# A decoder layer on eight cores: the first query group as a unit of its own, the last out-projection split, unread products before the last turns, one head norm on GpSimd

**Profile.** The page is one execution under the profiler, slowest core; times in us unless marked ns, Lnnn a source line. Parts: engine busy times, 40 slices in busy tenths (PEclk is TensorE's granted clock), DMA queues, the critical chain, the costliest instruction groups (busy, mean ns, idle before and its releaser), DMA issues.

```text
span 507.4 us, 8609 instructions; the slowest of 8 cores (501.3 to 507.4 us)
## 1 busy us (share of the span) xinstructions
PE 382.5 (75%) x2502; PEld 215.9 (43%) x2502; DVE 435.2 (86%) x950; ACT 317.8 (63%) x792; POOL 239.7 (47%) x313
## 2 busy tenths in 40 slices
PE   0888999979899876877968675885558670938965
PEld 0334544644445555445445543443443440715423
DVE  3715676579999999999999999999998999999471
ACT  1125654475847876999899599865355871728221
POOL 2143416121642346456475546662844963348501
PEclk9998899989999996677989669798978985878997
DMA  6997485513225152523405343001021100020010
GB/s 183 326 340 246 152 258 185 180 42 87 66 65 137 40 179 56 176 96 125 166 3 150 120 141 110 1 1 42 1 63 51 34 21 1 1 63 0 23 42 22
DMA packets 22735, 50.69 MB, mean 100 GB/s; under 512 B 5024, under 2 KB 12704, under 8 KB 18848
## 3 DMA queue, kind: packets, MB, share of 16 engines
q1 hardware_dynamic: 22688, 50.13, 31.5%
HBM read 38.82 MB, written 3.15 MB: 83 GB/s over the span
## 4 chain that ended last, share of the span: by engine, by line
DVE 42%; PE 30%; issue 11%; POOL 6%; ACT 4%; DMA 3%; SPq 2%; DVEq 1%; POOLq 0%; ACTq 0%
DVE wa L1242 19%; DVE top L1235 16%; PE bank L875 14%; POOL wa L1673 2%; PE bank L827 2%; DVE snb L1419 2%; PE bank L887 2%; PE bank L775 2%; PE bank L907 2%; SPq L663 2%; DMA cq_stack<-part 1%; DMA wa<-in_wa 1%; PE bank L795 1%; PE bank L942 1%; PE bank L880 1%
## 5 line engine op out<-in xcount | busy, mean ns | idle before, releaser
L1242 DVE MATCH_REPLACE8 wa<-top,wa 128x512 f32<-128x512 f32 x224 | 149.6, 675 | 0.0
L1235 DVE MAX8 top<-wa 128x8 f32<-128x512 f32 x224 | 142.9, 679 | 0.0
L1112 ACT ACTIVATE PT<-bank 128x512 f32<-128x512 f32 (+3 forms) x128 | 66.8, 527 | 6.2 <-PE bank L775 6.0
L1673 POOL TENSOR_TENSOR wa<-wa 128x512 f32<-128x512 f32 x54 | 67.8, 1276 | 2.9 <-ACT wa L1141 2.9
L875 PE MATMUL bank<-wa,xT 128*128 128x512 f32 x96 | 50.8, 670 | 5.1 <-DVE wa L1450 4.4
L847 PE MATMUL bank<-ck_stack,cq_stack 128*128 128x512 f32 x64 | 35.7, 560 | 22.6 <-DMA cq_stack<-part 16.7
L942 PE MATMUL bank<-mlp,late 128*128 128x512 fp8e4 x128 | 35.7, 434 | 18.5 <-DVE late L1382 8.0
L1141 ACT ACTIVATE wa<-wa,cnb 128x512 f32<-128x512 f32 x56 | 40.6, 744 | 12.7 <-DVE wa L1242 8.3
L775 PE MATMUL bank<-ident,wa 128*128 128x128 f32 x224 | 41.7, 321 | 7.9 <-ACT PT L1112 7.9
L1656 POOL TENSOR_SCALAR stage<-stage,winv 128x512 f32<-128x512 f32 x48 | 32.3, 692 | 21.0 <-DMA stage<-in_mlp 20.6
L1133 ACT ACTIVATE sP<-sP,snb 128x128 f32<-128x128 f32 (+3 forms) x64 | 35.8, 565 | 8.4 <-DVE snb L1419 8.3
(11 more groups left out here) (168 smaller groups left out, 787.6 us busy)
## 6 DMA issues: line engine op xcount, KB each, us to landing
stage<-in_mlp SPq DMA_DIRECT2D x24, 1024.0 KB, 6.1
ck_stack<-part SPq DMA_DIRECT2D x64, 64.0 KB, 2.0
wa<-in_wa SPq DMA_DIRECT2D x4, 768.0 KB, 10.3
cq_stack<-part SPq DMA_DIRECT2D x48, 48.0 KB, 2.0
late<-x_rows SPq DMA_DIRECT2D x8, 256.0 KB, 2.8
late<-in_x SPq DMA_DIRECT2D x4, 256.0 KB, 10.6
mlp<-in_ctx_t SPq DMA_DIRECT2D x1, 1024.0 KB, 9.8
mlp<-in_wck SPq DMA_DIRECT2D x1, 1024.0 KB, 11.6
```

The source lines that it names most:

```text
L1112: act.activation(PT[C.turned_into(label)][:, 0:n], turned_ps[C.bank_of(label)][:, 0:n], ACT.Copy, scale=1.0 / REPLACED if which == "cross" ...
L1235: dve.max(top8[:, c % 2, j, r, :], src).then_inc(topk, step("topk", (c, r, "max", j)))
L1242: dve.match_replace(cW(c, j), top8[:, c % 2, j, r, :], src, REPLACED).then_inc(topk, step("topk", (c, r, "replace", j)))
L1673: pool.tensor_tensor(cS(m, j), cS(m, j), cW(m, j), ALU.mult).then_inc(cprob, step("cprob", (m, j)))
```

**Starting point.**

| what | value |
|---|---|
| time, median of 3 runs | 508.7 us (508.62 to 509.43) |
| the profiled execution | 509.18 us, span 507.4 us on its slowest core (501.3 to 507.4 us over the cores), mean granted clock 0.871 |
| busy: PE, DVE, ACT, POOL | 382.5, 435.2, 317.8, 239.7 us |
| DVE busy in 80 to 100, 100 to 120 us | 14.76 and 15.75 of 20 us |
| DVE busy in 120 to 200, 200 to 347 us | 80.00 of 80, 146.86 of 147 us |
| DVE busy in 347 to 387, 387 to 450 us | 38.39 of 40, 62.56 of 63 us |
| DVE busy in 470 to 507.4 us | 16.29 of 37.4 us |
| granted clock in 200 to 347, 450 to 470, 470 to 507.4 us | 0.80, 0.76, 0.91 of full speed |

**Reference program.**

```python
# self attention: 16 heads of 32
q, k, v = split(layernorm(x) @ W_attn + b_attn)
q, k = layernorm(q, q_gamma, q_beta), layernorm(k, k_gamma, k_beta)     # over a head's 32 values
attn = softmax(where(causal, q @ k.T * 32 ** -0.5, lowest))
x = x + (attn @ v) @ W_proj + b_proj
# cross attention against ctx (512 rows)
Q, K, V = layernorm(x) @ Wq.T + bq, ctx @ Wk.T + bk, ctx @ Wv.T + bv
scores = Q @ K.T / sqrt(32)
top, at = top_k(scores, 32)
x = x + (softmax(top) @ V[at]) @ Wo.T + bo
# MLP: weights to {-1, 0, 1} / scale, rows to 8 bits by their largest value
h = silu(bitlinear(layernorm(x), w_gate)) * bitlinear(layernorm(x), w_up)
x = x + bitlinear(h, w_down)
```

**Patch.** It has these parts:

- The unit `cross_qT` of tile 0 is split: `first_q` makes the queries of group 0, and ScalarE reads and stacks them as soon as that is done; the other three groups follow as `cross_qT`.
- The chunks 0 to 2 of the last out-projection (`cross_out` of tile 3), which stood at the start of slot 24, are split: chunks 0 and 1 go ahead of the seventh item of slot 23, chunk 2 behind the row scales in slot 24.
- `keep_clock` puts 16 products of 512 columns that nobody reads behind the last `up` product, into the bank that the first `hT` turn takes next.
- The head norm of tile 3 goes from VectorE to GpSimd.
- On VectorE the last unit's probabilities of heads 2 and 3 follow their own last replacement, and `stack_rows`, the MLP and the row sums stand at other places among the searches. On GpSimd `inner_quant` and `feed_ln` trade places, as does `top_sum` of head 2 with a later step on ScalarE.
- The tables of projections, weight loads and feeds have other slots and cells.

```diff
@@ -39,6 +39,8 @@
 EARLY = 2
+WARM = 16
+ON_POOL = 3
@@ -48,10 +50,10 @@
-FEED = (-5, -3, 2, 5)
+FEED = (-5, -3, 2, 4)
-W_ABS_AT = (-3, -1, 1, 2, 2, 3, 3, 4, 4, 5, 5, 5)
+W_ABS_AT = (-3, -3, 1, 2, 2, 3, 3, 4, 4, 5, 5, 5)
@@ -169,16 +171,16 @@
 PROJECTIONS = (
-    (-3, 0, "self_qk", 0, 0), (-3, 0, "self_qk", 0, 1), (-3, 3, "self_v", 0),
-    (-1, 0, "self_qk", 1, 0), (-1, 4, "cross_kT", 0), (-1, 5, "self_kT", 0),
-    (-1, 5, "self_qT", 0), (0, 0, "self_qk", 1, 1), (1, 7, "self_v", 1),
-    (3, 1, "self_qT", 1), (3, 3, "self_kT", 1), (3, 4, "self_qk", 2, 0),
-    (4, 0, "self_qk", 2, 1), (4, 7, "self_v", 2), (5, 4, "cross_v", 2),
+    (-3, 0, "self_qk", 0, 0), (-3, 0, "self_qk", 0, 1), (-3, 5, "self_v", 0),
+    (-1, 3, "cross_kT", 0), (-1, 4, "self_qT", 0), (-1, 5, "self_kT", 0),
+    (-1, 7, "self_qk", 1, 1), (0, 0, "self_qk", 1, 0), (1, 7, "self_v", 1),
+    (3, 1, "self_kT", 1), (3, 3, "self_qT", 1), (3, 3, "self_qk", 2, 0),
+    (3, 7, "self_qk", 2, 1), (4, 7, "self_v", 2), (5, 6, "cross_v", 2),
     (6, 4, "cross_kT", 1), (6, 5, "self_kT", 2), (7, 0, "self_qT", 2),
-    (7, 0, "self_qk", 3, 0), (7, 1, "self_qk", 3, 1), (7, 4, "cross_kT", 2),
-    (8, 0, "cross_v", 0), (8, 4, "cross_v", 1), (8, 4, "cross_kT", 3),
-    (8, 4, "self_v", 3), (8, 5, "cross_v", 3), (9, 7, "self_qT", 3),
-    (10, 1, "self_kT", 3),
+    (7, 0, "self_qk", 3, 1), (7, 1, "self_qk", 3, 0), (7, 4, "cross_kT", 2),
+    (7, 6, "cross_v", 1), (8, 0, "cross_v", 0), (8, 3, "cross_kT", 3),
+    (8, 4, "self_v", 3), (8, 6, "cross_v", 3), (9, 7, "self_qT", 3),
+    (11, 1, "self_kT", 3),
@@ -195,7 +197,7 @@
     if cross_q_tile(s) is not None:
-        u[2].append(("cross_qT", cross_q_tile(s)))
+        u[2].extend([("first_q", 0)] * (cross_q_tile(s) == 0) + [("cross_qT", cross_q_tile(s))])
@@ -205,7 +207,7 @@
         u[0 if x2_tile(s) == NT - 1 else 7].append(("x2T", x2_tile(s)))
-    for early, cell in ((True, 2), (False, 5)):
+    for early, cell in ((True, 2), (False, 6)):
@@ -244,7 +246,7 @@
 ACT_READS = {"hT": 1, "x2T": 1, "gate": 2, "up": 1, "self_qk": 2, "self_v": 1, "cross_v": 1,
-             "self_kT": 1, "cross_kT": 2, "self_qT": 1, "cross_qT": 2, "feed": 1}
+             "self_kT": 1, "cross_kT": 2, "self_qT": 1, "cross_qT": 2, "first_q": 2, "feed": 1}
@@ -907,6 +909,13 @@
+                    def keep_clock():
+
+                        freed(pe, ("hT", NT - 1, 0))
+                        for k in range(WARM):
+                            pe.matmul(shared_ps[C.bank[("hT", NT - 1, 0)]][:], x2T[:, (NT - 1) % 2, k % NC, :], wuT[:, k % NC, 0:512],
+                                      start=True, stop=True)
@@ -955,11 +964,11 @@
                                 mm = down_part(u[1], n)
-                        elif kind == "cross_qT":
+                        elif kind in ("first_q", "cross_qT"):
                                 pe.wait_ge(wcq_in, 16)
-                            for g in range(NG):
+                            for g in range(1) if kind == "first_q" else range(int(u[1] == 0), NG):
@@ -977,13 +986,15 @@
                         mm.then_inc(shared_full, step("shared_full", u))
+                        if u == ("up", NT - 1, NF - 1):
+                            keep_clock()
                     for s in slots:
-                        if s == CROSS_OUT[-1]:
-                            out_projection(("cross_out", NT - 1), range(NC - 1))
                         for n, ((which, j), cell) in enumerate(zip(items(s), cells(s))):
+                            if s == TAIL - 1 and n == HG+2:
+                                out_projection(("cross_out", NT - 1), range(2))
@@ -999,6 +1010,8 @@
                                 row_scales(s)
+                                if s == TAIL:
+                                    out_projection(("cross_out", NT - 1), range(2, NC - 1))
@@ -1082,14 +1095,17 @@
                             else:
+                                rest = slice(P if u[1] == 0 else 0, S)
                                 for r, dst in enumerate((part[k][:, 0, :], part[k][:, 1, :].bitcast(F32))):
-                                    read(r, dst, ps[:], ACT.Copy)
-                                if u[1] == 0:
-                                    act.wait_ge(shared_read, upto("shared_read", (u, 0)))
-                                    for j in range(HG):
-                                        for r in (0, 1):
-                                            act.activation(cq_stack[r * HD:(r + 1) * HD, 0, j, :],
-                                                           part[k][j * HD:(j + 1) * HD, 0, 0:P].bitcast(F32), ACT.Copy).then_inc(stack_high, 1)
+                                    read(r, dst[:, rest], ps[:, rest], ACT.Copy)
+                        elif kind == "first_q":
+                            for r, dst in enumerate((part[1][:, 0, :], part[1][:, 1, :].bitcast(F32))):
+                                read(r, dst[:, 0:P], ps[:, 0:P], ACT.Copy)
+                            act.wait_ge(shared_read, upto("shared_read", (u, 0)))
+                            for j in range(HG):
+                                for r in (0, 1):
+                                    act.activation(cq_stack[r * HD:(r + 1) * HD, 0, j, :],
+                                                   part[1][j * HD:(j + 1) * HD, 0, 0:P].bitcast(F32), ACT.Copy).then_inc(stack_high, 1)
@@ -1120,7 +1136,7 @@
                         if which == "cross" and m < EARLY:
-                            act.wait_ge(wq_abs, LOADS)
+                            act.wait_ge(wq_abs, LOADS - 1 + m)
@@ -1166,7 +1182,7 @@
                         c = s - LAG
-                        if k == 0:
+                        if k == 1:
@@ -1174,8 +1190,8 @@
                             top_sum(c, 0)
+                        elif k == 4:
                             cross_exp(c, 1)
-                        elif k == 4:
@@ -1241,11 +1257,13 @@
                                     topk, step("topk", (c, r, "replace", j)))
+                                if r == ROUNDS - 1:
+                                    probability(c, j)
                         if cross_q_tile(s) == 0:
-                            dve.wait_ge(shared_read, upto("shared_read", (("cross_qT", 0), 1)))
+                            dve.wait_ge(shared_read, upto("shared_read", (("first_q", 0), 1)))
@@ -1404,7 +1422,7 @@
                         t = norm_tile(s)
-                        if t is not None:
+                        if t is not None and t < ON_POOL:
@@ -1472,8 +1490,6 @@
                         c = s - LAG
-                        probability(c - 1, 2)
-                        probability(c - 1, 3)
@@ -1483,17 +1499,17 @@
                         top(c, 1, FIRST_MAX)
+                        stack_rows(s)
+                        mlp(s - 1, False)
+                        self_maxima(s, 0)
+                        top(c, 1, ROUND_1)
                             cross_rows(s)
-                        stack_rows(s)
-                        mlp(s - 1, False)
+                        top(c, 1, ROUND_2)
+                        reciprocals(s + 1)
                             cross_rows(s)
-                        self_maxima(s, 0)
-                        top(c, 1, ROUND_1)
-                        top(c, 1, ROUND_2)
                         self_maxima(s, 1)
-                        reciprocals(s + 1)
@@ -1633,6 +1649,14 @@
+                    def head_norm(s):
+                        t = norm_tile(s)
+                        if t is not None and t >= ON_POOL:
+                            q = sx[t % 2][:].rearrange("p k (h d) -> p (k h) d", d=HD)
+                            pool.wait_ge(shared_read, max(upto("shared_read", (("self_qk", t, k), 1)) for k in range(2)))
+                            pool.tensor_tensor(q, q, srs[:].unsqueeze(2).to_broadcast([P, 2 * H, HD]), ALU.mult).then_inc(
+                                shat_done, step("shat_done", t))
@@ -1642,6 +1666,9 @@
                                 rstd_done, step("rstd_done", (t, 1)))
+                            if t >= ON_POOL:
+                                pool.wait_ge(rstd_done, upto("rstd_done", (t, 1)))
+                                head_norm(s)
@@ -1716,15 +1743,15 @@
                         low_parts(now[0] + now[1] + now[2])
-                        inner_quant(s - 1)
+                        feed_ln(s + 1)
                         cross_bias(c, 1)
-                        feed_ln(s + 1)
                         low_parts(now[6] + now[7])
+                        inner_quant(s - 1)
                         rows_ln(s)
```

**Predicted.** VectorE, busy with top-k searches nearly every microsecond from 120 to 450 us, was taken as the bound; 3.0 + 1.2 + 2.5 + 1.0 = 7.7 us saved gave about 501.0 us, range 496.5 to 505.5.

**Effect.** Change in run time: -1.1%.

The changed kernel took 503.6 us and the kernel before 509.06 us on the same chip, medians of four executions each; in one of the four the cores of a die ran at a lower clock and the time was 14 or 21 us longer, and without it the medians are 503.07 and 508.70 us. The ratio of the others is 0.9885 with a 95% interval of 0.9852 to 0.9917: 5.9 us faster (4.2 to 7.5; 508.7 us times the ratio's distance from 1).

What follows compares the result with a forecast made beforehand.

Steps and rivals of the forecast that it cites:

- The step on the tail: Behind the dense stretch: moving the out-projection's early chunks and GpSimd's rounding brings the last rows forward, 2.5 us.
- The step on the start: Before the first cross score: group 0's read by ScalarE can begin about 3.7 us earlier, counted as 3.0 us.
- The head norm: In VectorE's dense stretch of top-k searches: tile 3's head norm leaves VectorE, counted as 1.2 us.
- The clock's 1.0 us: Before tile 3's turned hidden rows: unread products bridge TensorE's gap, keep the clock's upper level and save waits, 1.0 us.
- The way to slower: New orders hold VectorE up in the dense stretch; unread products at the lower clock delay the turns; 511 us, slower 0.07.

**Why the prediction was right, and which of its steps missed.**

The forecast was 501.0 us with a range of 496.5 to 505.5, 7.7 us less than before; measured were 503.6 us and, by the ratio, 5.9 us less. The sum had four terms: 3.0 us at the start, 1.2 us for the head norm, 2.5 us from the order of the tail, 1.0 us from the clock. The one at the start was three times what came; the other three were near. That the time lies in the range is owed to them and to the range's 9 us.

**The main cause is the tail's order.** Behind the last replacement (the end of VectorE's last search) stand the value products (last probabilities times values), GpSimd's normalisation of their result, the last out-projection and the addition that makes the last rows. From that replacement to that addition it took 11.60 us before and 7.93 us after, the mean of eight cores: 3.7 of the 5.3 us by which the kernel's way from the first query product to VectorE's end shrank. Of the 3.7 us, 1.5 are not gained but moved: with the last unit's two probabilities back behind the last replacement the addition came 9.45 us behind it, the searches ahead ended 1.1 us earlier, and the ratio was 0.9891 for 0.9885. The other 2.2 us (11.60 to 9.45) are the order of the out-projection and of the rounding, still more than the start (1.0 us), the head norm (1.0) and the clock (0.7) gave each.

Neither of these two pays alone. With the out-projection's early chunks back ahead of the value products the changed kernel had 11.66 us there, its later rounding notwithstanding. With the chunks split and nothing else changed, the kernel before had 11.29 us and gained no time (ratio 0.9996, 0.9971 to 1.0021): the value products came 2.0 us earlier, but GpSimd had just begun 2.70 us of rounding of tile 2's hidden rows, and the last normalisation stood behind it. With the rounding alone put back, the changed kernel had 9.14 us and a ratio of 0.992, 1.8 us slower with overlapping intervals. That it lost no more goes with the moved probabilities: the reciprocal that starts the rounding came 4.4 us behind the last replacement there, 6.3 us in the kernel before, and 6.0 us in the changed kernel with the probabilities put back. The split with the moved probabilities and nothing else was not tried.

**The step on the tail was right in kind and near in size: 2.5 us forecast, 2.2 measured with the probabilities left in their place.** The sum left their move out. One of its premises failed without harm: the rounding was to come no earlier, and it came 1.8 us earlier behind the last replacement. The chunks' price of 2.84 us held only at the upper level of the clock; put back in the changed kernel they took 4.09 to 5.48 us on five cores.

**The step on the start failed: 3.0 us forecast, 1.0 measured.** It took the 3.7 us between the first and the last query group, by which ScalarE can read the first group earlier, as a lead that the first search would get. But the first cross score is a product of TensorE, and it stands behind the other three groups there all the same. In the kernel before it started 9.26 us behind the first query product on all eight cores, after TensorE had been idle for 1.52 us (this is the row of its slowest core):

```profile
104.44 0.50 PE L847 MATMUL bank<-ck_stack,cq_stack 128*128 128x512 f32 x1 [1.52 <-ACT sP L1126]
```

It waited for ScalarE's read of an earlier score, which stood behind ScalarE's stacking of the queries; VectorE's part of the stacking began anywhere from 6.1 to 7.9 us behind the first query product and moved the score on no core. The split took that wait away, and no more: the score now followed TensorE's own work without a gap, 7.2 to 7.7 us behind the first query product on six cores, and the second search's first maximum came at 12.3 to 12.9 us for 14.1. On the other two cores the first two groups ran at the lower level of the clock (2.08 us each for 1.16), and nothing was won (14.1 and 14.2 us). VectorE's last weight reduction, which waited up to 3.4 us for its load and ended just ahead of VectorE's stacking on all eight cores, is the smaller part: on the three cores where VectorE's part held the score, it came at 7.6 or 7.7 instead of 7.2 us. With the group put back among the four, five of the six cores with an unlowered clock had the 14.1 us of the kernel before again. With the reduction moved behind the stacking and the other three groups behind the first scores, the first score came at 4.9 us and the searches began 5.2 us earlier, yet they ended 5.2 us later: up to 160 us VectorE waited 11.0 us among them, for 0.7 in the changed kernel (the slowest core of each). The ratio to the kernel before was 1.0058: a lead at the start is worth nothing where the stretch behind it cannot be fed as early.

**The head norm was sized right, but its gain does not show in its stretch.** The dense stretch, from that second first maximum to the last replacement, was 355.18 us before and 355.28 after. With the last two probabilities put back it was 354.21 us, 1.0 less than before, for the 1.2 forecast. In the changed kernel the probability that now stands ahead of the last replacement put 0.75 back, and waits for ScalarE between 286 and 300 us, 0.3 to 2.3 us in all on four cores, put back another part. With the norm back on VectorE the kernel was 1.1 us slower, which its interval does not separate from no change.

**The clock's 1.0 us came in one place and was half lost in another.** From the first turn (transposition by TensorE) of tile 3's hidden rows to the end it took 8.38 us before and 7.14 us after the change, and 8.07 us in the changed kernel without the 16 unread products. But three of eight cores, the slowest among them, fell to the lower level all the same, and three of the five that did not had already fallen for a while in the 32 `gate` and `up` products right ahead of the sixteen, which took 8.75 us there for 7.07. From the addition of the last rows to the end the gain was 0.7 us, all told, and without the products the ratio was 0.9878 for 0.9885. The forecast took the products as sure to hold the clock. They are not, but they do act: in the traces of eight kernels with them 44 of 64 cores kept the upper level behind them (four down products in 1.02 us), in those of three kernels without them none of 24. The Trainium skill, "TensorE: Matmul & The Clock Gate", section "What's actually happening", says that the clock is throttled by default and that activity releases the throttle. The 44 cores agree; the 20 others show 1.86 us for the same four products, behind the same 16 and 1.96 us of idle time.

**The way to slower did not come.** It had the new orders hold VectorE up in the dense stretch: they did by no more than 2.3 us on any core. The 16 products took 3.62 us, at the upper level, and ended 1.6 to 2.0 us before the turns could start.

What stays open: the four tail parts alone (the split, the unread products, the moved probabilities and the later rounding) gave 1.6 us (0.9969), and the undone parts account for the rest only roughly. The new tables of projections and feeds were not tried alone, nor the moved row sums on VectorE.

**What to carry to other kernels.**

When two engines each hold something ahead of the same result, removing one of the two is worth little (0.3 us of 11.60 here); look for the second hold before pricing the first, and test the pair. Before pricing an earlier operand, find the instruction that first needs it and read how long its engine was idle just before: the lead is worth about that idle time. Here it was 1.52 us on TensorE, 1.2 to 1.8 us were won on six cores, and the operand was ready 3.7 us earlier. When a step grows shorter, look whether the step beside it grew: 1.5 of 3.7 us were moved and not gained. A gain on most cores is no gain where the slowest core does not share it.

**What the runs showed of the hardware.**

Three cores fell to the lower clock behind the same sixteen products (3.62 us) and the same 1.96 us of idle time behind which two others kept the upper level: the down products that followed took 1.86 or 1.02 us for four. Over all traces 44 of 64 cores kept it with the sixteen products, and none of 24 without. And a whole stretch of 80 us ran at a granted clock of 0.81 on two cores of one die, while the two others of that die had 0.98 and 0.96 and core 5 had 1.00; VectorE was busy 5.7 us less there than on core 5.
